# Attention scores of a grouped softmax: from one full-precision product to three products of high and low float32r parts

## The chip, the cores and the metric

The kernel runs on 1 core of one Trainium2 chip. The time is the device time of one execution in microseconds (us), median of 3 runs. The engines are PE (TensorE matmul), PEld (TensorE weight load), DVE (VectorE), ACT (ScalarE), POOL (GpSimd) and SP (SyncE, which issues the DMAs here).

## The reference

A two-layer decoder on x of shape (16, 56, 256) with a context of shape (16, 1500, 256): gated delta rule, context attention and routed swiglu in layer 0; feature attention, grouped cross attention and a routed lora MLP in layer 1. Only the grouped cross attention of layer 1 is touched. Cut to what matters, it computes, with 16 query heads, 4 key/value heads and a head dimension of 128:

```
q = rms_norm(x @ Wq)  in heads   (16 batches, 16 heads, 56, 128)
k = rms_norm(ctx @ Wk) in heads  (16 batches, 4 groups, 1500, 128)
v = ctx @ Wv                     (16 batches, 4 groups, 1500, 128)
p = softmax(q @ k.T * 128 ** -0.5)      # head h uses group h // 4
x = x + (p @ v) @ Wo
```

All inputs are float32.

## The kernel before

`grouped_attention` first runs `grouped_queries` (query projection and norm, written to `scratch_q` in DRAM), then `grouped_softmax`, which is the function that changes. The values `v` were written to `values_hbm` in earlier stages.

`grouped_softmax` works through 8 pairs of batches (`PAIRS`), so 16 batches. A batch has 8 steps (`HP`), here called h0 to h7; a step takes two heads of one batch (2 x 56 = 112 rows). Two steps share one of the four key groups. Every engine runs its own queue of instructions, and the order of each queue comes from one list of tasks, made by `plan` for a pair of batches; `pairs` runs it for the first pair, then in a hardware loop, then for the last pair. In a step the tasks are:

- `scores`: PE multiplies the queries of two heads (`qT`, 112 columns of weights) with the keys of the group (`kT`, 128 partitions x 1500) in three blocks of 500 columns into the three PSUM banks `ps_s`. The next step's `scores` must wait until the exponential of this step has read `ps_s` (`s.exped`). For h0 it also waits until the last keys of its batch are copied (`copied`).
- DVE takes the negated maximum of the 1500 scores (`negmax`), ACT the exponential and its sum (`exp`), DVE the reciprocal and the scaling (`norm`, in place in `prob`).
- `turn_probs`: PE transposes the step before's probabilities in three rounds of four tiles through two PSUM banks `ps_t`; ACT copies rounds 0 and 1 to `pT`, DVE round 2.
- `early_values` (even steps, 8 products) and `late_values` (odd steps, 4 products) multiply with the values of the two steps before; ACT copies the result to `oT`. Once in a pair, `project` multiplies with Wo.
- Between them the keys of the NEXT batch are made, tile by tile of 125 keys, 12 tiles in a batch, in the steps given by the table `TILES`: `make_keys` (PE, six products in float32r: the context in high and low parts `piece`, the weights in high and low parts `wk_split`, with `SPLIT_TERMS = ((0, 0), (0, 1), (1, 0))`), `square_keys` (ACT), `sum_keys` (DVE), then in the step after `scale_keys` (POOL takes the power -1/2, `krms`; DVE scales to `kn`), and `turn_keys` (PE transposes, ACT copies to `kT`). After every fourth tile POOL does a `split`: it rounds a raw piece of the context of 128 x 1000 to float32r and subtracts (`split_piece`, two POOL instructions).

A product in plain float32 shows in the trace as two MATMUL records, a product in float32r as one.

Ahead of the first step stands a prologue: the 12 key tiles of the first batch are made with nothing else to do. `val` holds the values of two batches, filled by one DMA per batch; `qT` holds the queries of two batches.

## Time and profile before

| | |
|---|---|
| median of 3 runs | 3584.17 us (3583.94 to 3584.92) |
| the profiled execution's own time | 3579.66 us |
| its span | 3577.8 us |
| PE busy | 3159.4 us, 88% of the span |
| PEld busy | 2261.2 us, 63% |
| DVE busy | 2068.8 us, 58% |
| ACT busy | 1187.6 us, 33% |
| POOL busy | 989.9 us, 28% |
| first and last score product | 2152.4 and 3373.9 us |

The span is the time from the first to the last instruction in the trace; the own time is the device time of that one execution. Busy PE is the time in which at least one matmul is in flight. The grouped softmax takes about 1290 us of the span.

### The profile page before, as it was taken

The numbers are of one execution on the slowest core, as the hardware profiler recorded it, in microseconds if no ns is written. First come the engines' busy times: TensorE is split into PE (matmuls) and PEld (weight loads), VectorE is DVE, ScalarE is ACT, GpSimd is POOL, SyncE is SP. The second block draws the span as 40 slices with busy tenths as digits, with TensorE's granted clock in tenths as the row PEclk, the third lists the DMA queues.
The fourth block names the chain that finished last, engine by engine and source line by source line (L and its number), as shares of the span: only waits on it lengthen the run. The fifth ranks groups of instructions, "written<-read, shape, count | busy, mean of one in ns | idle before, by whom it ended". The sixth has DMA issues, their size and how long they took to land. (4 is left out here: it accounts for less than half of the span.)

```text
span 3577.8 us, 45785 instructions
## 1 busy us (share of the span) xinstructions
PE 3159.4 (88%) x15160; PEld 2261.2 (63%) x15160; DVE 2068.8 (58%) x3047; ACT 1187.6 (33%) x2054; POOL 989.9 (28%) x839
## 2 busy tenths in 40 slices
PE   6899889989988979879977669999999999999868
PEld 4448546753854564479943336777777777777655
DVE  5755875677567652255558445655656565565451
ACT  3332333323233321122212234444444444444320
POOL 1304321431333130044206333332333233232010
PEclk8999999999999989889988889999999999999979
DMA  1250043015103416611026231211111121111010
GB/s 39 62 163 3 24 133 92 20 46 157 29 25 95 130 51 274 245 71 53 18 72 171 86 138 64 88 70 58 57 63 63 63 88 68 57 57 52 1 37 11
DMA packets 163101, 276.78 MB, mean 77 GB/s; under 512 B 82737, under 2 KB 110849, under 8 KB 156785
## 3 DMA queue, kind: packets, MB, share of 16 engines
q1 hardware_dynamic: 109168, 199.08, 16.4%
q10 hardware_dynamic: 53760, 75.52, 6.5%
q8 instruction: 94, 1.54, 0.2%
q14 instruction: 79, 0.64, 0.1%
HBM read 208.63 MB, written 65.93 MB: 77 GB/s over the span
## 5 line engine op out<-in xcount | busy, mean ns | idle before, releaser
L2099 POOL TENSOR_TENSOR gx_krms_sb<-gx_kmean_sb,minus_half_sb 125x4 f32<-125x4 f32 x192 | 193.5, 1008 | 835.3 <-DVE gx_kmean_sb L2124 835.3
L2001 PE MATMUL gx_ps_s<-gx_kT_sb,gx_qT_sb 128*112 128x500 f32 x768 | 346.8, 588 | 18.4 <-ACT gx_kT_sb L2052 14.8
L2031 PE MATMUL gx_ps_o<-gx_pT_sb,gx_val_sb 125*128 125x224 f32 x1536 | 316.3, 356 | 0.0
L2138 DVE TENSOR_REDUCE gx_negmax_sb<-gx_ps_s 112x1 f32<-112x1500 f32 x128 | 220.3, 1721 | 161.2 <-PE gx_ps_s L2001 161.1
L1979 PE MATMUL gx_ps_k<-ga_wk_sb,ga_piece_sb 128*125 128x512 f32 x1152 | 303.2, 410 | 6.6 <-PEq L1687 6.6
L2122 DVE TENSOR_REDUCE gx_kssq_sb<-gx_ksq_sb 125x4 f32<-125x512 f32 x192 | 131.6, 686 | 271.3 <-ACT gx_ksq_sb L2066 271.3
L2031 PEld LDWEIGHTS gx_ps_o<-gx_pT_sb,gx_val_sb 125*128 125x128 f32 x1536 | 281.2, 190 | 0.1
L472 PE MATMUL gv_psv<-gv_wv_sb,gv_vraw_sb 128*128 128x512 f32 x576 | 261.3, 602 | 15.9 <-ACT gv_vstage_sb L480 15.9
L381 DVE SCALAR_TENSOR_TENSOR gp_conv_sb<-gp_raw_sb,gp_w_sb,gp_conv_sb 128x896 f32<-128x896 f32 x192 | 242.0, 1266 | 39.3 <-ACT gp_conv_sb L369 34.7
L2016 PEld LDWEIGHTS gx_ps_t<-ident_sb,gx_prob_sb 112*125 112x125 f32 x1536 | 203.6, 189 | 85.6 <-issue 60.1
L303 PE MATMUL gp_proj<-xnT_sb,gp_w_sb 128*128 128x448 f32 x512 | 222.1, 580 | 34.1 <-DMA gp_w_sb<-gdn_w 27.2
L2057 ACT COPY gx_pT_sb<-gx_ps_t 125x448 f32<-125x448 f32 x256 | 124.1, 532 | 373.8 <-PE gx_ps_t L2016 373.8
L1979 PEld LDWEIGHTS gx_ps_k<-ga_wk_sb,ga_piece_sb 128*125 128x125 f32 x1152 | 210.2, 190 | 52.2 <-issue 7.9
L2001 PEld LDWEIGHTS gx_ps_s<-gx_kT_sb,gx_qT_sb 128*112 128x112 f32 x768 | 134.4, 177 | 159.1 <-issue 130.6
L2016 PE MATMUL gx_ps_t<-ident_sb,gx_prob_sb 112*125 112x112 f32 x1536 | 214.1, 276 | 13.7 <-ACT gx_pT_sb L2057 11.9
L2073 ACT ACTIVATE gx_prob_sb<-gx_ps_s,gx_negmax_sb 112x1500 f32<-112x1500 f32 x128 | 193.4, 1511 | 55.6 <-DVE gx_negmax_sb L2138 55.6
L472 PEld LDWEIGHTS gv_psv<-gv_wv_sb,gv_vraw_sb 128*128 128x128 f32 x576 | 110.3, 193 | 159.8 <-issue 115.9
L2066 ACT ACTIVATE gx_ksq_sb<-gx_ps_k 125x512 f32<-125x512 f32 x192 | 114.6, 597 | 194.3 <-PE gx_ps_k L1979 190.0
L1323 PE MATMUL sw_up<-rs_xs_sb,rs_ws_sb 128*128 128x448 f32 x768 | 161.8, 371 | 17.3 <-PEq L1249 15.6
L303 PEld LDWEIGHTS gp_proj<-xnT_sb,gp_w_sb 128*128 128x128 f32 x512 | 100.4, 203 | 119.8 <-issue 107.6
L1323 PEld LDWEIGHTS sw_up<-rs_xs_sb,rs_ws_sb 128*128 128x128 f32 x768 | 144.4, 190 | 32.6 <-issue 15.7
L2148 DVE TENSOR_SCALAR gx_prob_sb<-gx_prob_sb,gx_rtotal_sb 112x1500 f32<-112x1500 f32 x128 | 146.5, 1144 | 4.5
(288 smaller groups left out, 5687.6 us busy)
## 6 DMA issues: line engine op xcount, KB each, us to landing
gx_val_sb<-values_hbm SPq DMA_DIRECT2D x16, 3072.0 KB, 10.0
values_hbm<-gv_vstage_sb ACTq DMA_DIRECT2D x144, 256.0 KB, 2.4
ca_kv_sb<-c_ctx SPq DMA_DIRECT2D x16, 1536.0 KB, 10.6
ca_kvT_sb<-c_ctxT SPq DMA_DIRECT2D x16, 1500.0 KB, 14.3
ga_raw_sb<-x_ctxT SPq DMA_DIRECT2D x48, 500.0 KB, 3.4
gv_vraw_sb<-c_ctxT ACTq DMA_DIRECT2D x72, 256.0 KB, 3.2
rs_raw_sb<-s_w SPq DMA_DIRECT2D x8, 1536.0 KB, 6.4
values_hbm<-fm_vstage_sb ACTq DMA_DIRECT2D x36, 256.0 KB, 2.6
```

What stands on the lines that cost most here:

```text
L303: last = nc.tensor.matmul(proj[:, q % 4, 0:HALF], wt[h % 2][:, q // 2, c, :], k.xnT[:, c, (q % 2) * HALF:(q % 2 + 1) * HALF], start=(c == ...
L381: nc.vector.scalar_tensor_tensor(out=dst, in0=raw[:, tile, :, tap:tap + SEQ], scalar=wc[h % 2][:, tile, tap:tap + 1], in1=dst, op0=ALU.mul ...
L472: last = self.nc.tensor.matmul(self.ps[:, x % 2, :], self.raw[:, slot, c, x % 2 * KT:x % 2 * KT + 128], self.w[:, c, :], start=(c == 0), s ...
L1323: last = nc.tensor.matmul(up[:, (q % 2) * 2 + m, 0:HALF], w13[j][a][m][:, c, f * 128:(f + 1) * 128], k.xs[:, b, c, half * HALF:(half + 1) ...
L1979: last = nc.tensor.matmul(ps_k[0:KT, tile % 2, :], piece[:, slot, a, c, lo:lo + KT], wk[:, b, c, :], start=((c, a, b) == terms[0]), stop=( ...
L2001: last = nc.tensor.matmul(ps_s[0:PT, b, 0:KS], qT[:, j, 2 * h:2 * h + 2, :], kT[:, j, h // 2, b * KS:(b + 1) * KS], start=True, stop=True)
L2016: last = nc.tensor.transpose(ps_t[0:KT, bank, x * PT:(x + 1) * PT], prob[:, e % 2, (n * QT + x) * KT:(n * QT + x + 1) * KT], k.ident[0:PT, ...
L2031: last = nc.tensor.matmul(ps_o[:, 0, 0:2 * PT], val[0:KT, j, x, h // 2 * 128:(h // 2 + 1) * 128], pT[:, x], start=(x == 0), stop=(x == NKT ...
L2073: nc.scalar.activation(prob[:, e % 2, :].rearrange("q (b n) -> q b n", b=NKS), ps_s[0:PT, :, 0:KS], ACT.Exp, bias=negmax[:, e % 2:e % 2 + ...
L2099: nc.gpsimd.tensor_tensor(krms[:, tile % 2], kmean[:, tile % 2], k.minus_half[0:KT, 0:4], ALU.pow)\
L2138: nc.vector.tensor_reduce(negmax[:, e % 2:e % 2 + 1], ps_s[0:PT, :, 0:KS], AX.XY, ALU.max, negate=True).then_inc(s.negmax, 1)
L2148: nc.vector.tensor_scalar_mul(prob[:, e % 2, :], prob[:, e % 2, :], rtotal[:, e % 2:e % 2 + 1]).then_inc(s.probn, 1)
```

## The change

The scores are no longer one float32 product per block of 500 keys but three float32r products (high x high, high x low, low x high), 9 per step. The parts have to be made:

- ACT rounds the keys of the next group (128 x 1500) to float32r at the end of every even step (`high_keys`, into `khalf`), and POOL subtracts in the following odd step (`low_keys`). `khalf` has two slots; the scores of an even step wait for `low_keys` of their group (`s.k_low`) in place of the wait on `copied`.
- POOL makes the two parts of a batch's queries (128 x 896 each) in step h0 of the batch before (`halve_queries`, into `qhalf`); `scores` of h0 wait for it (`s.q_split`). In the prologue it does so ahead of its first `root`.
- `val` holds two groups of values of 128 columns each in place of two batches; SP loads each group by a DMA of its own (64 in place of 16, with rows of 512 bytes in place of 2048), behind a wait on `s.pv`. The raw context pieces and the queries are loaded between them.
- The table `TILES` becomes `[2, 2, 2, 2, 2, 2, 0, 0]`.

```diff
@@ -1802,7 +1802,7 @@
     HP = XH // 2
-    TILES = [2, 2, 1, 2, 2, 2, 1, 0]
+    TILES = [2, 2, 2, 2, 2, 2, 0, 0]
     FIRST = [sum(TILES[:h]) for h in range(HP + 1)]
     QT = 4
...
         kT = sb(nc, ctx, "gx_kT", [128, 2, XKV, CTX])
-        val = sb(nc, ctx, "gx_val", [128, 2, NKT, XKV * XD])
-        qT = sb(nc, ctx, "gx_qT", [128, 2, XH, SEQ])
+        khalf = sb(nc, ctx, "gx_khalf", [128, 2, 2, CTX], F32R)
+        val = sb(nc, ctx, "gx_val", [128, 2, NKT, XD])
+        qraw = sb(nc, ctx, "gx_qraw", [128, XH, SEQ])
+        qhalf = sb(nc, ctx, "gx_qhalf", [128, 2, 2, XH, SEQ], F32R)
         oT = sb(nc, ctx, "gx_oT", [128, XH, PT])
...
+                if h % 2 and not (last and j == 1 and h == HP - 1):
+                    tasks.append(("low_keys", e, (h // 2 + 1) % XKV, None, None))
+                if h == 0 and not (last and j == 1):
+                    tasks.append(("halve_queries", e, 0, None, None))
...
+                if h % 2 == 0 and not (last and j == 1 and h == HP - 2):
+                    tasks.append(("high_keys", e, (h // 2 + 1) % XKV, None, so_far()))
...
+        def slab(i, e, group):
+            following = group == 0
+            return (e // HP + following) % 2, 2 * XKV * i + XKV * (e // HP + following) + group
...
-            def load_values(batch, slot, used):
+            def load_values(batch, group, used):
                 if used is not None:
                     sp.wait_ge(s.pv, used)
-                sp.dma_start(val[:, slot], k.values_hbm[batch]).then_inc(s.val_in[slot], 16)
+                sp.dma_start(val[:, group % 2], k.values_hbm[batch][:, :, group * XD:(group + 1) * XD])\
+                    .then_inc(s.val_in[group % 2], 16)
+            def load_queries(i, j, split):
+                if split is not None:
+                    sp.wait_ge(s.q_split, split)
+                sp.dma_start(qraw[:], k.scratch_q[i, :, j]).then_inc(s.q_in, 16)
...
-                load_q(i, 1, None if first else 2 * HP * i)
-                for q in range(PIECES + 2, PIECES + 3 if last else 3 * PIECES + 2):
-                    load(2 * PIECES * i + q)
-                    if q == PIECES + 2:
-                        load_values(i * 2 + 1, 1, None if first else HP * i)
-                    if q == 2 * PIECES + 2:
-                        load_q(i + 1, 0, 2 * HP * i + HP)
-                        load_values(i * 2 + 2, 0, HP * i + HP // 2)
+                for j in range(2):
+                    for g in range(1, XKV + 1):
+                        batch, group = i * 2 + j + g // XKV, g % XKV
+                        if last and j == 1 and group == 0:
+                            continue
+                        load_values(batch, group, None if first and j == 0 and g == 1 else HP * i + XKV * j + g - 1)
+                        q = (j + 1) * PIECES + g + 1
+                        if g < XKV and not (last and (j == 1 or g > 1)):
+                            load(2 * PIECES * i + q)
+                        if g == 2 and not last:
+                            load_queries(i + 1, j, 2 * i + j + 2)
...
-                        pe.wait_ge(s.q_in[j], 16 * i + 16)
-                        for b in range(2):
-                            pe.wait_ge(copied[b], use[b])
+                        pe.wait_ge(s.q_split, 2 * i + j + 1)
+                    if h % 2 == 0:
+                        pe.wait_ge(s.k_low, HP * i + e // 2 + 1)
                     pe.wait_ge(s.exped, step)
                     for b in range(NKS):
-                        last = nc.tensor.matmul(ps_s[0:PT, b, 0:KS], qT[:, j, 2 * h:2 * h + 2, :],
-                                                kT[:, j, h // 2, b * KS:(b + 1) * KS], start=True, stop=True)
+                        for x, (of_q, of_k) in enumerate(SPLIT_TERMS):
+                            last = nc.tensor.matmul(ps_s[0:PT, b, 0:KS], qhalf[:, j, of_q, 2 * h:2 * h + 2, :],
+                                                    khalf[:, h // 2 % 2, of_k, b * KS:(b + 1) * KS],
+                                                    start=(x == 0), stop=(x == len(SPLIT_TERMS) - 1))
                     last.then_inc(s.scored, 1)
...
-                        if h == 0:
-                            pe.wait_ge(s.val_in[j], 16 * i + 16)
+                        pe.wait_ge(s.val_in[h // 2 % 2], 64 * i + 32 * (e // HP) + h // 4 * 16 + 16)
...
+            def high_keys(slot, count, group, step, copies):
+                if group == 0:
+                    for b in range(2):
+                        act.wait_ge(copied[b], copies[b])
+                if step is not None and not (isinstance(step, int) and step < 2):
+                    act.wait_ge(s.scored, step)
+                nc.scalar.copy(khalf[:, group % 2, 0], kT[:, slot, group]).then_inc(s.k_high, 1)
...
+            high_keys(0, 0, 0, None, (NKT // 2, NKT // 2))
...
+            def low_keys(slot, count, group):
+                pool.wait_ge(s.k_high, count + 1)
+                nc.gpsimd.tensor_tensor(khalf[:, group % 2, 1], kT[:, slot, group], khalf[:, group % 2, 0],
+                                        ALU.subtract).then_inc(s.k_low, 1)
+            def halve_queries(batch, slot, used):
+                pool.wait_ge(s.q_in, 16 * batch + 16)
+                if not (isinstance(used, int) and used == 0):
+                    pool.wait_ge(s.scored, used)
+                nc.gpsimd.tensor_tensor(qhalf[:, slot, 0], qraw[:], k.ones[:, 0:1].unsqueeze(2)
+                                        .broadcast_to([128, XH, SEQ]), ALU.mult).then_inc(s.q_high, 1)
+                pool.wait_ge(s.q_high, batch + 1)
+                nc.gpsimd.tensor_tensor(qhalf[:, slot, 1], qraw[:], qhalf[:, slot, 0], ALU.subtract)\
+                    .then_inc(s.q_split, 1)
...
+            halve_queries(0, 0, 0)
             for tile in range(NKT):
                 root(tile, tile)
                 if tile % QT == QT - 1:
                     split(tile // QT + 2, tile // QT % 2)
+            low_keys(0, 0, 0)
```

On PE, in the first pair of batches from h6's scores to the second batch's h0, these rows stand before. (`gx_ps_k` is a key tile being made, `gx_ps_t<-...kn` its transposition, `gx_ps_t<-...prob` the transposed probabilities, `gx_ps_o` the values product, `gx_ps_s` the scores; x counts the products.)

```order
L2001 MATMUL gx_ps_s<-gx_kT_sb,gx_qT_sb 112x500 x3
L2016 MATMUL gx_ps_t<-ident_sb,gx_prob_sb 125x112 x12
L2031 MATMUL gx_ps_o<-gx_pT_sb,gx_val_sb 128x224 x8
L1987 MATMUL gx_ps_t<-ident_sb,gx_kn_sb 128x125 x8
L1979 MATMUL gx_ps_k<-ga_wk_sb,ga_piece_sb 125x512 x6
L2001 MATMUL gx_ps_s<-gx_kT_sb,gx_qT_sb 112x500 x3
L2016 MATMUL gx_ps_t<-ident_sb,gx_prob_sb 125x112 x8
L2031 MATMUL gx_ps_o<-gx_pT_sb,gx_val_sb 128x224 x4
L2016 MATMUL gx_ps_t<-ident_sb,gx_prob_sb 125x112 x4
L1987 MATMUL gx_ps_t<-ident_sb,gx_kn_sb 128x125 x4
L2001 MATMUL gx_ps_s<-gx_kT_sb,gx_qT_sb 112x500 x3
L2016 MATMUL gx_ps_t<-ident_sb,gx_prob_sb 125x112 x12
```

And of the change:

```order
L2020 MATMUL gx_ps_s<-gx_khalf_sb,gx_qhalf_sb 112x500 x9
L2036 MATMUL gx_ps_t<-ident_sb,gx_prob_sb 125x112 x12
L2050 MATMUL gx_ps_o<-gx_pT_sb,gx_val_sb 128x224 x8
L2005 MATMUL gx_ps_t<-ident_sb,gx_kn_sb 128x125 x8
L2020 MATMUL gx_ps_s<-gx_khalf_sb,gx_qhalf_sb 112x500 x9
L2036 MATMUL gx_ps_t<-ident_sb,gx_prob_sb 125x112 x8
L2050 MATMUL gx_ps_o<-gx_pT_sb,gx_val_sb 128x224 x4
L2036 MATMUL gx_ps_t<-ident_sb,gx_prob_sb 125x112 x4
L2020 MATMUL gx_ps_s<-gx_khalf_sb,gx_qhalf_sb 112x500 x9
L2036 MATMUL gx_ps_t<-ident_sb,gx_prob_sb 125x112 x12
L2050 MATMUL gx_ps_o<-gx_pT_sb,gx_val_sb 128x224 x8
L1997 MATMUL gx_ps_k<-ga_wk_sb,ga_piece_sb 125x512 x12
```

The scores are 9 products in place of 3, and the key tiles of steps h6 and h7 have moved to earlier steps: h6 (the first scores row) makes none, h7 (the second) neither makes nor transposes one.

On ACT, from h5's exponential to h7's in the same batch, these rows stand before (`gx_kT` are the copies of transposed keys, `gx_ksq` the squares, `gx_pT` the copies of transposed probabilities):

```order
L2073 ACTIVATE gx_prob_sb,gx_total_sb<-gx_ps_s,gx_negmax_sb 112x1500
L2086 COPY gx_oT_sb<-gx_ps_o 128x4x56
L2052 COPY gx_kT_sb<-gx_ps_t 128x4x125 x2
L2066 ACTIVATE gx_ksq_sb<-gx_ps_k 125x512 x2
L2057 COPY gx_pT_sb<-gx_ps_t 125x4x112 x2
L2073 ACTIVATE gx_prob_sb,gx_total_sb<-gx_ps_s,gx_negmax_sb 112x1500
L2052 COPY gx_kT_sb<-gx_ps_t 128x4x125 x2
L2066 ACTIVATE gx_ksq_sb<-gx_ps_k 125x512
L2057 COPY gx_pT_sb<-gx_ps_t 125x4x112 x2
L2073 ACTIVATE gx_prob_sb,gx_total_sb<-gx_ps_s,gx_negmax_sb 112x1500
```

And of the change:

```order
L2092 ACTIVATE gx_prob_sb,gx_total_sb<-gx_ps_s,gx_negmax_sb 112x1500
L2107 COPY gx_oT_sb<-gx_ps_o 128x4x56
L2071 COPY gx_kT_sb<-gx_ps_t 128x4x125 x2
L2085 ACTIVATE gx_ksq_sb<-gx_ps_k 125x512 x2
L2076 COPY gx_pT_sb<-gx_ps_t 125x4x112 x2
L2092 ACTIVATE gx_prob_sb,gx_total_sb<-gx_ps_s,gx_negmax_sb 112x1500
L2071 COPY gx_kT_sb<-gx_ps_t 128x4x125 x2
L2116 CAST gx_khalf_sb<-gx_kT_sb 128x1500
L2076 COPY gx_pT_sb<-gx_ps_t 125x4x112 x2
L2092 ACTIVATE gx_prob_sb,gx_total_sb<-gx_ps_s,gx_negmax_sb 112x1500
```

The CAST of 1500 elements stands behind the key copies of h6 and ahead of the probability copies of h7; elsewhere it stands behind the squares of an even step.

On POOL, from the root of tile 4 of a batch to the next batch, these rows stand before (`gx_krms` is a root, `ga_piece` the two instructions of a split):

```order
L2099 TENSOR_TENSOR gx_krms_sb<-gx_kmean_sb,minus_half_sb 125x4 x5
L1675 TENSOR_TENSOR ga_piece_sb<-ga_raw_sb,ones_sb 128x1000
L1678 TENSOR_TENSOR ga_piece_sb<-ga_raw_sb,ga_piece_sb 128x1000
L2099 TENSOR_TENSOR gx_krms_sb<-gx_kmean_sb,minus_half_sb 125x4 x3
L1675 TENSOR_TENSOR ga_piece_sb<-ga_raw_sb,ones_sb 128x1000
L1678 TENSOR_TENSOR ga_piece_sb<-ga_raw_sb,ga_piece_sb 128x1000
L2099 TENSOR_TENSOR gx_krms_sb<-gx_kmean_sb,minus_half_sb 125x4 x4
```

And of the change, from the roots of h5 to the next batch's h2:

```order
L2129 TENSOR_TENSOR gx_krms_sb<-gx_kmean_sb,minus_half_sb 125x4 x2
L2149 TENSOR_TENSOR gx_khalf_sb<-gx_kT_sb,gx_khalf_sb 128x1500
L2129 TENSOR_TENSOR gx_krms_sb<-gx_kmean_sb,minus_half_sb 125x4 x2
L1675 TENSOR_TENSOR ga_piece_sb<-ga_raw_sb,ones_sb 128x1000
L1678 TENSOR_TENSOR ga_piece_sb<-ga_raw_sb,ga_piece_sb 128x1000
L2149 TENSOR_TENSOR gx_khalf_sb<-gx_kT_sb,gx_khalf_sb 128x1500
L2156 TENSOR_TENSOR gx_qhalf_sb<-gx_qraw_sb,ones_sb 128x896
L2159 TENSOR_TENSOR gx_qhalf_sb<-gx_qraw_sb,gx_qhalf_sb 128x896
L2129 TENSOR_TENSOR gx_krms_sb<-gx_kmean_sb,minus_half_sb 125x4 x2
L2149 TENSOR_TENSOR gx_khalf_sb<-gx_kT_sb,gx_khalf_sb 128x1500
L2129 TENSOR_TENSOR gx_krms_sb<-gx_kmean_sb,minus_half_sb 125x4 x2
```

Before, the two splits shown are those of h5 and h7. In the change splits stand in even steps, the subtractions of keys (128x1500) in odd steps, and the two instructions for the queries (128x896) at the start of a batch.

## Rows read from the trace of the kernel before

**Rows 1.** One batch: length, busy PE, PEld, DVE, ACT, POOL, granted clock, DMA.

```profile
2540.86:2615.61 74.75, 72.42 (x360) 55.87 (x360) 46.10 (x69) 34.93 (x60) 24.39 (x19) 1.00 0.21 75
```

**Rows 2.** Timeline of PE (start, length, work), score products of h0 to h7.

```profile
2540.86 2.76 PE L2001 MATMUL gx_ps_s<-gx_kT_sb,gx_qT_sb 128*112 128x500 f32 x6 [0.99 <-ACT gx_kT_sb L2052]
...
2551.03 2.68 PE L2001 MATMUL gx_ps_s<-gx_kT_sb,gx_qT_sb 128*112 128x500 f32 x6
...
2578.60 2.68 PE L2001 MATMUL gx_ps_s<-gx_kT_sb,gx_qT_sb 128*112 128x500 f32 x6
...
2589.60 2.68 PE L2001 MATMUL gx_ps_s<-gx_kT_sb,gx_qT_sb 128*112 128x500 f32 x6
...
2599.16 2.68 PE L2001 MATMUL gx_ps_s<-gx_kT_sb,gx_qT_sb 128*112 128x500 f32 x6
...
2608.78 2.68 PE L2001 MATMUL gx_ps_s<-gx_kT_sb,gx_qT_sb 128*112 128x500 f32 x6
...
2615.61 2.77 PE L2001 MATMUL gx_ps_s<-gx_kT_sb,gx_qT_sb 128*112 128x500 f32 x6 [0.92 <-ACT gx_kT_sb L2052]
```

**Rows 3.** Timeline of PE, around the last key tile made and in the last batch.

```profile
3315.20 1.64 PE L1979 MATMUL gx_ps_k<-ga_wk_sb,ga_piece_sb 128*125 128x512 f32 x6
3316.67 2.68 PE L2001 MATMUL gx_ps_s<-gx_kT_sb,gx_qT_sb 128*112 128x500 f32 x6
...
3331.13 2.68 PE L2001 MATMUL gx_ps_s<-gx_kT_sb,gx_qT_sb 128*112 128x500 f32 x6
3333.65 1.02 PE L2016 MATMUL gx_ps_t<-ident_sb,gx_prob_sb 112*125 112x112 f32 x8
...
3337.26 2.77 PE L2001 MATMUL gx_ps_s<-gx_kT_sb,gx_qT_sb 128*112 128x500 f32 x6 [0.63 <-ACT gx_prob_sb L2073]
```

**Rows 4.** Timeline of all engines around the start of one odd step.

```profile
2511.79 1.06 ACT L2052 COPY gx_kT_sb<-gx_ps_t 128x500 f32<-128x500 f32 x2 [1.91 <-PE gx_ps_t L1987]
...
2511.94 3.01 PE L1979 MATMUL gx_ps_k<-ga_wk_sb,ga_piece_sb 128*125 128x512 f32 x12
...
2514.78 2.67 PE L2001 MATMUL gx_ps_s<-gx_kT_sb,gx_qT_sb 128*112 128x500 f32 x6
...
2514.98 0.60 ACT L2066 ACTIVATE gx_ksq_sb<-gx_ps_k 125x512 f32<-125x512 f32 x1 [0.79 <-PE gx_ps_k L1979]
...
2516.58 1.01 POOL L2099 TENSOR_TENSOR gx_krms_sb<-gx_kmean_sb,minus_half_sb 125x4 f32<-125x4 f32 x1 [0.37 <-DVE gx_kmean_sb L2124]
...
2517.92 0.97 ACT L2057 COPY gx_pT_sb<-gx_ps_t 125x448 f32<-125x448 f32 x2 [2.34 <-PE gx_ps_t L2016]
```

**Rows 5.** Groups by line and shape on ACT and POOL (busy, mean ns).

```profile
L1745 ACT CAST ga_wk_sb<-gq_wraw_sb 128x1024 fp32r<-128x1024 f32 x1 | 1.0, 1045 | 0.0
...
L1678 POOL TENSOR_TENSOR ga_piece_sb<-ga_raw_sb,ga_piece_sb 128x1000 fp32r<-128x1000 f32 x48 | 111.6, 2324 | 3.8
L1675 POOL TENSOR_TENSOR ga_piece_sb<-ga_raw_sb,ones_sb 128x1000 fp32r<-128x1000 f32 x48 | 88.9, 1852 | 11.0 <-DMA ga_raw_sb<-x_ctxT 11.0
...
L1424 POOL TENSOR_TENSOR rs_ws_sb<-rs_raw_sb,rs_ws_sb 128x2048 fp32r<-128x2048 f32 x1 | 4.5, 4496 | 2.4 <-ACT rs_ws_sb L1417 2.4
```

**Rows 6.** The scaling of the probabilities: duration ns min/median/max, first and last start.

```profile
L2148 DVE TENSOR_SCALAR gx_prob_sb<-gx_prob_sb,gx_rtotal_sb x128: 1000/1002/1525, 2161.3 to 3378.2; 112x1500 f32<-112x1500 f32 x128
```

**Rows 7.** The prologue: DMA of queries, POOL timeline, first score product.

```profile
2105.96 0.42 SPq L1938 DMA_DIRECT2D gx_qT_sb<-scratch_q  x1
...
DMA to landing us min/median/max: 3.1/3.8/6.2
...
2110.14 1.01 POOL L2099 TENSOR_TENSOR gx_krms_sb<-gx_kmean_sb,minus_half_sb 125x4 f32<-125x4 f32 x1 [12.90 <-DVE gx_kmean_sb L2124]
...
2151.64 2.29 POOL L1678 TENSOR_TENSOR ga_piece_sb<-ga_raw_sb,ga_piece_sb 128x1000 fp32r<-128x1000 f32 x1
...
L2001 PE MATMUL gx_ps_s<-gx_kT_sb,gx_qT_sb x768: 580/582/1147, 2152.4 to 3373.9; 128*112 128x500 f32 x192
```

**Rows 8.** DMA issues of the page (KB each, us to landing), values.

```profile
gx_val_sb<-values_hbm SPq DMA_DIRECT2D x16, 3072.0 KB, 10.0
```

More of the change, by code:

```diff
@@ L2077, in task @@
                     square(key_tile(i, e, n)[1], n)
+                elif kind == "high_keys":
+                    high_keys(*slab(i, e, n), n, step, use)
                 elif kind == "turn_keys":
```

18 lines of the change are left out of this document (10 added, 8 removed).

## The prediction

> **What bounds the kernel now.** I read three views, in this order. The table of stretches says that in one batch of the stage PE has a matmul in flight in 72.42 of 74.75 us at a granted clock of 1.00, that is the upper of the two levels, 2.4 GHz, and every other engine is far below that [rows 1]. So PE's queue sets the time here, and a microsecond taken from it is a microsecond gained, except where PE waits. The PE timeline then gives the eight steps as distances between the starts of the score products: h0 10.17, h4 11.00, h5 9.56, h6 9.62, h7 6.83 us; only ahead of h0 does PE wait, 0.9 to 1.0 us, for ACT's last key copy [rows 2]. The last batch, which makes no keys, shows what stands behind PE: its bare odd step takes 6.13 us from scores to scores and ends in a wait of 0.63 us for ACT's exponential [rows 3]. That is the chain scores, maximum, exponential, next scores, since there is one set of score banks. No step can be shorter than it.
>
> **The scores on PE.** Before, a step's scores take 3333.65 - 3331.13 = 2.52 us [rows 3]. After, they are nine float32r products of 500 columns. The nearest rows are the key tiles, float32r with 512 columns: 12 products take 2514.78 - 2511.94 = 2.84 us [rows 4], 6 take 3316.67 - 3315.20 = 1.47 us [rows 3]. The difference gives 1.37 / 6 = 0.228 us for each, and 0.10 us once per run, where a run follows plain float32 work. For 500 columns I take 0.228 x 500 / 512 = 0.223 us: nine take 2.01 us. A step saves 0.51 us where its scores follow a key tile (h1 to h6), 0.41 us elsewhere. Bounds: at worst 0.228 each (2.05 us), at best the pure stream of columns at 2.4 GHz, 0.208 each (1.87 us).
>
> The Trainium skill (TensorE: Matmul & The Clock Gate, section "Wait — 56ns, not 53.3ns?") has warm back-to-back matmuls start every N / 2.4 GHz plus 2.5 ns, 215.7 ns at 512 columns. This trace shows 228 ns for float32r in this kernel. By the page's rule the nine products would take 1.90 us, and the sum would come out 12 us lower.
>
> **Keys spread anew.** Twelve tiles are made per batch as before, now two in each of h0 to h5. I build the new batch from steps that exist. h0: 10.17 - 0.41 = 9.76. h1, h3, h5 are odd steps with two tiles turned and two made, like h5 of before: 9.56 - 0.51 = 9.05 each. h2, h4 are like h4: 11.00 - 0.51 = 10.49 each. h6 makes no tile: 9.62 - 1.47 - 0.51 = 7.64 [rows 2, 3].
>
> h7 has only scores, transposes and the short values product. The chain of the exponential would allow 6.13 - 0.41 = 5.72 us. But h0's scores also wait for the low keys. Counted from h7's first score product, the copies of the last two key tiles end as they do behind the transposes of [rows 4]: 2511.79 + 1.06 - 2511.94 = 0.91 us. ACT's CAST of 1500 elements costs 1045 ns x 1500 / 1024 = 1.53 us at most [rows 5]. POOL's subtraction of 1500: from 2324 ns at 1000 and 4496 ns at 2048 elements, 2324 + 500 x 2.07 = 3360 ns [rows 5]. With 0.1 us for two signals: 0.91 + 1.53 + 3.36 + 0.1 = 5.90 us. So h7 takes 5.90 and PE waits about 1.0 us at its end, as it does before h0 today.
>
> Sum of the batch: 9.76 + 3 x 9.05 + 2 x 10.49 + 7.64 + 5.90 = 71.43 against 74.75 (2615.61 - 2540.86): 3.32 us gained. There are 15 batches that make keys: 49.8 us. The last one gains 8 x 0.41 = 3.3 us, even in its odd steps, because the chain behind PE begins with the scores. Together 53.1 us.
>
> **The work added elsewhere, costed at nothing.** ACT's CAST in h0, h2, h4 stands behind the second square, which ends 2514.98 + 0.60 - 2514.78 = 0.80 us into the next step; it is over at 2.33 at the latest. What is queued behind it is the first probability copy, which starts 3.14 us into the step today [rows 4] and 2.63 after. The cover is 0.3 us; if the CAST were longer by more, PE would wait for the transposes' banks, one for one. In odd steps POOL's second root ends 2516.58 + 1.01 - 2514.78 = 2.81 us into the step [rows 4], the subtraction at 6.2 us, and the scores that need it start at 9.05: 2.8 us of cover. Splits now stand in even steps only; two instructions of 1.85 and 2.32 us [rows 5] from 2.8 to 7.0 us, with the next roots 3 us later. The queries' two parts (1.66 + 2.08 us by [rows 5] x 0.896) are wanted a whole batch later.
>
> The values come by four loads of a quarter each; a group is free one step and a half after its last use and wanted two steps after that, about 20 us; even the whole batch's load lands in 10.0 us [rows 8]. Rows of 512 bytes can be slower, but not so as to use that up. The raw pieces wait behind the values in SP's queue: each is sent after the late values of h1, h3, h5 and wanted by the split in the step after; half a step, some 4 us, is left and what the split feeds is wanted two steps on.
>
> **The prologue, paid once.** POOL now prepares the first queries before its first root. They are requested at 2105.96, land 3.8 us later, and take 1.66 + 2.08 us and two signals: 2113.7. The root was taken at 2110.14 [rows 7]; the chain of the twelve tiles is serial, so all of it moves by 3.6 us. At the end the low keys stand behind the last split: 2151.64 + 2.29 + 3.36 + 0.1 = 2157.4, where the first scores started at 2152.4 [rows 7]: 5.0 us. Together 8.6 us (6 to 12, since the landing ranges from 3.1 to 6.2 us).
>
> **Sum.** 53.1 - 8.6 = 44.5 us. The profiled execution took 3579.66 us (its span of 3577.8 and 1.9 us around it): 3535.2 us. The median of the runs is 4.5 us above the profiled one, so 3539.7, say 3540 us.
>
> **Rival 1, faster than the rows say (0.12).** The products stream as the columns do at the granted 2.4 GHz, 0.208 us each, so a step's take 1.87 us. The 0.14 us more counts in h0 to h6 of 15 batches and in the 8 steps of the last, 113 steps: 15.8 us more, 3524 us. Against it stand the runs of 12 and 6 key products at 0.228 [rows 3, 4]. It is nearly what the rule of the Trainium skill cited above would give.
>
> **Rival 2, the halves of the keys come late (0.17).** h7 hangs on a chain of two helpers with no cover left. If VectorE and GpSimd slow each other, it grows. A scaling of the probabilities takes 1000 ns alone and up to 1525 [rows 6]; if the subtraction stretched by the same half, 3.36 would become 5.1, h7 1.7 us longer in 15 batches: 26 us less gain, 3565 us. For it: both read SBUF in the same microseconds. Against: in h7 the maximum and the copies read PSUM, and the scaling falls outside the subtraction.
>
> **Rival 3, slower than before (0.05).** GpSimd's work shuts VectorE's scaling out altogether. In h0 it runs against the queries' parts, which start with the step and end at 3.9 us. Shut out until then, the scaling of 1.0 us ends at 4.9 instead of 1.3, and the transposes that need it could have started at 2.1: 2.8 us of stall in 15 batches, 42 us, and the gain of 44.5 is gone. From 3.0 us per batch on it decides the sign; the subtractions of h1, h3, h5 would add to it. Against: the longest of 128 scalings is 1525 ns [rows 6], though splits of 4.2 us ran beside some; with 1525 it ends at 1.8 us, still covered.
>
> The Trainium skill (GPSIMD Engine Reference, section 4.1) says of elementwise work "Elementwise add/mul/max on a tile": use VectorE, GpSimd being about twice as slow for two inputs, and its key points name contention over the SBUF interfaces. The trace agrees as to the contention (1525 against 1000 ns); the rule speaks against this change, and rivals 2 and 3 are what it would cost.
>
> **How the numbers follow.** The forecast has 0.66, with a range of its own of 3526 to 3552: 2.05 us of scores per step costs 4.5 us, half of rival 1 gives 8, the prologue is good for 3 either way, and a stall of 0.5 us per batch costs 7.5. The rivals have 0.12, 0.17 and 0.05. A measurement of this kernel tells about 0.2%, 7 us, from no change. The range of 3522 to 3562 takes in rival 1 and the cheaper half of rival 2. Slower by more than 7 us: 0.05 (rival 3 and worse); within 7 us: 0.04 (its edge and the worst of rival 2); faster: 0.91.
>
> **What would show it.** Nine MATMUL records of the scores over some 2.0 us, h4 at 10.5 us and h7 at 5.9 us with PE waiting for the low keys (or at 5.7 for the exponential); CASTs of 1.4 to 1.5 us and subtractions of 3.4 us; probability copies that start 2.6 us into an odd step; first scores some 8.6 us later after the stage's start. Wrong would be: score products at another distance than 0.223 us; a PE wait for low keys in steps other than h0; a scaling above 1.6 us; waits for values or for a raw piece.

## The result, and the profile after

The kernel after takes 3564.09 us (median of 5 runs, 3563.01 to 3574.18), the kernel before beside it 3584.47 us (5 runs): the ratio is 0.9947, 95% interval 0.9931 to 0.9963. That is 20.4 us less where 44.5 were forecast, and outside the range of 3522 to 3562 us. The profiled executions, 3579.66 and 3563.88 us, lie 15.8 us apart.

The page of the kernel after begins so (busy time, share of the span, instructions):

```profile
span 3561.6 us, 47051 instructions
...
PE 3119.4 (88%) x15544; PEld 2341.2 (66%) x15544; DVE 2114.2 (59%) x3047; ACT 1276.6 (36%) x2118; POOL 1270.9 (36%) x935
```

PE lost 40 us of work (3159.4 before), but the span only 16.2. The PE timeline of one batch answers to [rows 2] and [rows 3] (start, length, work; in brackets the wait and who ended it):

```profile
3158.31 2.28 PE L2020 MATMUL gx_ps_s<-gx_khalf_sb,gx_qhalf_sb 128*112 128x500 f32 x9 [0.84 <-POOL gx_khalf_sb L2149]
3168.35 2.19 PE L2020 MATMUL gx_ps_s<-gx_khalf_sb,gx_qhalf_sb 128*112 128x500 f32 x9
3177.37 2.19 PE L2020 MATMUL gx_ps_s<-gx_khalf_sb,gx_qhalf_sb 128*112 128x500 f32 x9
...
3216.27 2.19 PE L2020 MATMUL gx_ps_s<-gx_khalf_sb,gx_qhalf_sb 128*112 128x500 f32 x9
3223.85 2.29 PE L2020 MATMUL gx_ps_s<-gx_khalf_sb,gx_qhalf_sb 128*112 128x500 f32 x9
3229.79 1.58 PE L2020 MATMUL gx_ps_s<-gx_khalf_sb,gx_qhalf_sb 128*112 128x500 f32 x6 [0.83 <-POOL gx_khalf_sb L2149]
```

This batch is almost the forecast one: h0 10.04 us (9.76 forecast), h1 9.02 (9.05), h6 7.58 (7.64), h7 5.94 (5.90) with a wait of 0.83 for the low keys, 71.48 in all (71.43). But not every batch is like it. The table of stretches, cut at the first score products of batches, answers to [rows 1] (length, busy PE, PEld, DVE, ACT, POOL, granted clock, DMA):

```profile
2460.79:2542.79 82.00, 77.44 (x417) 66.90 (x417) 47.50 (x70) 40.48 (x64) 40.93 (x25) 0.98 0.19 61
2542.79:2616.06 73.27, 68.93 (x384) 59.78 (x385) 52.29 (x69) 40.50 (x64) 44.00 (x26) 1.00 0.25 77
2616.06:2696.06 80.00, 77.06 (x416) 66.34 (x417) 46.92 (x70) 40.48 (x64) 40.47 (x24) 0.98 0.19 60
3158.31:3229.79 71.48, 68.94 (x384) 59.82 (x385) 48.45 (x69) 40.50 (x64) 43.06 (x25) 1.00 0.23 73
```

The first and third of these hold the projection as well, and last 78.5 to 78.9 us where nothing disturbs them. Batches that end a pair take 72.6 to 73.3 us for 71.5, those that begin one 80.0 to 82.0. All the excess lies around one point, the end of a pair. The timeline of all engines there:

```profile
2608.33 2.29 PE L2020 MATMUL gx_ps_s<-gx_khalf_sb,gx_qhalf_sb 128*112 128x500 f32 x9
...
2610.79 3.37 POOL L2149 TENSOR_TENSOR gx_khalf_sb<-gx_kT_sb,gx_khalf_sb 128x1500 fp32r<-128x1500 f32 x1 [2.17 <-ACT gx_khalf_sb L2116]
...
2612.84 0.59 PE L2036 MATMUL gx_ps_t<-ident_sb,gx_prob_sb 112*125 112x112 f32 x4
2613.19 0.57 SPq L1951 DMA_DIRECT2D gx_val_sb<-values_hbm  x1
...
2616.06 3.12 PE L2020 MATMUL gx_ps_s<-gx_khalf_sb,gx_qhalf_sb 128*112 128x500 f32 x8 [2.63 <-issue]
2619.65 0.58 PE L2020 MATMUL gx_ps_s<-gx_khalf_sb,gx_qhalf_sb 128*112 128x500 f32 x1 [0.47 <-issue]
...
2620.03 1.08 PE L2036 MATMUL gx_ps_t<-ident_sb,gx_prob_sb 112*125 112x112 f32 x8
```

The low keys are ready at 2610.79 + 3.37 = 2614.16, yet the scores start at 2616.06, after a wait called issue, one that no semaphore in the trace explains, and then their nine products take 4.0 us instead of 2.1. This happens at five places, the ends of pairs 2 to 6, where PE's hardware loop branches back. Against the undisturbed steps h7 is 1.27, 1.78, 1.17, 1.17 and 1.19 us too long, and the h0 behind it 3.5, 1.5, 3.3, 3.2 and 2.4: 20.5 us together.

The mean clock of 0.98 in that table hides a part of this. Windows cut more finely at the same boundary (length, busy PE, granted clock, DMA) show it:

```profile
2613.00:2616.00 3.00, 0.43 (x5) 1.00 0.47 140
2617.00:2620.00 3.00, 2.53 (x7) 0.50 0.10 25
2621.00:2624.00 3.00, 2.81 (x17) 1.00 0.02 5
```

PE is idle, and just behind that the granted clock is 0.50, the lower of the two levels (1.2 GHz), before it is 1.00 again. At all five boundaries such a stretch lies behind PE's idle time; at the undisturbed boundaries of this kernel, and at the boundaries between batches of the kernel before, there is none. So the 20.5 us have three parts: 6.6 us by which h7 is longer, while PE waits 2.0 to 2.6 us where it waits 0.83 otherwise; 6.8 us of a second wait called issue, ahead of the ninth score product of h0 (0.5 to 2.1 us each); and the remaining 7 us of h0, work at the lower clock (an estimate, by subtraction).

What lies there and nowhere before is a row in the DMA view. For the pair of batches from 2460 to 2616 us (packets, MB, share of 16 engines):

```profile
q1 hardware_dynamic: 14301, 10.66, 22.0%
q8 instruction: 9, 0.15, 0.4%
```

In the same stretch the kernel before has no row of an instruction queue at all. One of the packets falls in 2613 to 2615 us, where PE goes idle, and one in 2617 to 2619, ahead of the ninth product (the row of the queue in each of the two windows):

```profile
q8 instruction: 1, 0.02, 3.0%
q8 instruction: 1, 0.02, 3.4%
```

The first of them starts at 2613.35, and the scores start 2.71 us later. At the other four places the scores start 2.70 to 2.75 us after the start of such a packet too.

From the first to the last score product the stage's body takes 3355.5 - 2166.7 = 1188.8 us, against 3373.9 - 2152.4 = 1221.5 [rows 7]: 32.7 us gained of 53.1 forecast, and 20.4 missing, which is the stalls.

### The profile page after: what moved, and what is told of

It is laid out like the page before. It is cut to its first block and busy times, and to the rows that moved or that the text cites. A ratio compares the mean times of both kernels' runs of the same rounds, so it can differ in the third digit from the quotient of the medians.

```text
span 3561.6 us, 47051 instructions
## 1 busy us (share of the span) xinstructions
PE 3119.4 (88%) x15544; PEld 2341.2 (66%) x15544; DVE 2114.2 (59%) x3047; ACT 1276.6 (36%) x2118; POOL 1270.9 (36%) x935
## 3 DMA queue, kind: packets, MB, share of 16 engines
q8 instruction: 137, 2.24, 0.3%
## 5 line engine op out<-in xcount | busy, mean ns | idle before, releaser
L2020 PE MATMUL gx_ps_s<-gx_khalf_sb,gx_qhalf_sb 128*112 128x500 f32 x1152 | 292.3, 398 | 34.6 <-issue 23.4
L2020 PEld LDWEIGHTS gx_ps_s<-gx_khalf_sb,gx_qhalf_sb 128*112 128x112 f32 x1152 | 201.6, 177 | 88.7 <-issue 23.4
L2149 POOL TENSOR_TENSOR gx_khalf_sb<-gx_kT_sb,gx_khalf_sb 128x1500 fp32r<-128x1500 f32 x64 | 216.2, 3379 | 67.5 <-ACT gx_khalf_sb L2116 67.5
L2036 PE MATMUL gx_ps_t<-ident_sb,gx_prob_sb 112*125 112x112 f32 x1536 | 217.1, 278 | 14.2 <-ACT gx_pT_sb L2076 11.5
L2200 DVE TENSOR_SCALAR gx_prob_sb<-gx_prob_sb,gx_rtotal_sb 112x1500 f32<-112x1500 f32 x128 | 193.4, 1511 | 4.5
## 6 DMA issues: line engine op xcount, KB each, us to landing
ca_kv_sb<-c_ctx SPq DMA_DIRECT2D x16, 1536.0 KB, 10.7
```

The source lines that it names most:

```text
L2020: last = nc.tensor.matmul(ps_s[0:PT, b, 0:KS], qhalf[:, j, of_q, 2 * h:2 * h + 2, :], khalf[:, h // 2 % 2, of_k, b * KS:(b + 1) * KS], sta ...
L2036: last = nc.tensor.transpose(ps_t[0:KT, bank, x * PT:(x + 1) * PT], prob[:, e % 2, (n * QT + x) * KT:(n * QT + x + 1) * KT], k.ident[0:PT, ...
L2149: nc.gpsimd.tensor_tensor(khalf[:, group % 2, 1], kT[:, slot, group], khalf[:, group % 2, 0], ALU.subtract).then_inc(s.k_low, 1)
L2200: nc.vector.tensor_scalar_mul(prob[:, e % 2, :], prob[:, e % 2, :], rtotal[:, e % 2:e % 2 + 1]).then_inc(s.probn, 1)
```

## The experiments

The expectations speak of theories by letters. A: at the branch back PE must fetch its instructions anew, and the load of the next batch's values stands in the way. B: PE's instructions are too many, or used too quickly, for the fetch, whatever the DMAs do. C: the code of PE's loop is too long to stay in the engine, so each branch back fetches it anew. D: the fetch is too slow for so many instructions, branch or not. Each kernel was timed beside the kernel before on its chip (medians 3587.4 to 3589.6 us there, 3584.5 beside the kernel after), so kernels of different experiments are compared by their ratios and by steps of their traces, not by their medians. Experiments 5 and 6 were run once each, and they are read for their steps and packets, not for their times.

**1. The values load of the next batch later.** It waits for the first scores of that batch instead of the last use of its place.

```diff
-                if used is not None:
+                if isinstance(used, tuple):
+                    sp.wait_ge(s.scored, used[0])
+                elif used is not None:
                     sp.wait_ge(s.pv, used)
...
-                        load_values(batch, group, None if first and j == 0 and g == 1 else HP * i + XKV * j + g - 1)
+                        used = None if first and j == 0 and g == 1 else HP * i + XKV * j + g - 1
+                        load_values(batch, group, (2 * HP * i + HP * (j + 1) + 1,) if group == 0 else used)
```

> The changed kernel, with one edit on SP: the load of the next batch's first group of values is sent when the first scores of that batch are done, no longer behind the late values of h7. Theory A (at the loop's back-branch PE has to fetch its instructions anew, and the values' load, 1500 rows of 512 bytes over 5.1 us, stands in the way): the stalls called issue at the five back-branches go (1.2 to 1.8 us at the end of h7 and 1.5 to 3.5 us in h0 each, 20.5 us together); h7 is 5.95 and h0 10.05 to 10.1 us in all pairs, and the time falls by 18 to 20 us to about 3544 us. Theory B (PE's instructions are now too many or too quickly used for the fetch, whatever the DMAs do): the five stalls stay and the time stays at 3564 us within 3. If the stalls only move into h0 or h1, where the load now runs, A holds in part.

Measured: 3558.78 us, ratio 0.9920 (0.9907 to 0.9932). The timeline of PE at the same boundary:

```profile
2609.22 2.29 PE L2023 MATMUL gx_ps_s<-gx_khalf_sb,gx_qhalf_sb 128*112 128x500 f32 x9
...
2616.87 3.84 PE L2023 MATMUL gx_ps_s<-gx_khalf_sb,gx_qhalf_sb 128*112 128x500 f32 x9 [2.55 <-issue]
```

h7 is still 7.65 us, with a wait of 2.55 us called issue, though no values load is under way; h0 shrinks to 10.5 to 11.5. Of 20.5 us of stalls 12.0 stay, between what A and B forecast. So the load makes the stall longer, by 8.5 us in all, but is not what makes it. The second packet shows how: it starts 0.3 to 0.4 us after the first score product at each of the five boundaries, against 1.0 to 2.0 us in the kernel after, where the load's own packets run at that moment. The granted clock is at its lower level behind three of the five stalls; there h0 takes 11.2 to 11.5 us, at the other two 10.5 and 10.8.

**2. The kernel before with such a load.** 768 KB in rows of 512 bytes at each pair's end, here from DRAM to DRAM and used by nobody.

```diff
+    sp.wait_ge(s.pv, HP * i + HP - 1)
+    sp.dma_start(extra[i], k.values_hbm[i * 2 + 2][:, :, 0:XD]).then_inc(s.extra_in, 16)
```

> The kernel before, with one load added per pair on SP: 768 KB of values in rows of 512 bytes, from DRAM to DRAM and used by nobody, sent behind the late values of the last step of each pair, where the changed kernel sends its own. Theory A: PE stalls at the five back-branches as in the changed kernel, 2 to 5 us each (about 1 us of each hides in the wait for the key copy that is there anyway): 10 to 20 us slower than before. Theory B: no stall, within 2 us of before.

Measured: 3587.86 us, ratio 0.9996 (0.9985 to 1.0007); h7 6.84 and h0 10.16 us at every boundary (each within 0.02), no instruction packets. Such a load alone does nothing: A falls in so far as it lets any loop fetch anew. What it says of the load standing in the way was not put to the test here, since nothing is fetched; experiment 1 shows that part.

**3. Two products instead of three.** The product of the queries' low parts with the keys' high parts is left out, all transfers stay.

```diff
-    for x, (of_q, of_k) in enumerate(SPLIT_TERMS):
+    for x, (of_q, of_k) in enumerate(SPLIT_TERMS[:2]):
...
-                start=(x == 0), stop=(x == len(SPLIT_TERMS) - 1))
+                start=(x == 0), stop=(x == 1))
```

> The changed kernel without the third product of the scores (queries low times keys high is left out, so that part of the computation is missing): 6 products per step, as many PE instructions as the kernel before has in its scores. A step with 3 products fewer is 0.67 us shorter (0.223 each) in h0 to h6, h7 stays at about 5.9 because it waits for the low keys: 71.5 us per batch become 66.8. Theory A: the stalls at the five back-branches stay, at least 15 us together; time about 3564 - 75 = 3489 us. Theory B: they go or halve; about 3475 us.

Measured: 3468.82 us, ratio 0.9676 (0.9660 to 0.9692). A batch takes 66.72 us, 4.76 less than an undisturbed one of the kernel after. The time is 6 us under the 3475 of theory B, because all five stalls are gone. There is no stall at any boundary, and in the DMA view of the loop no instruction queue:

```profile
q1 hardware_dynamic: 13568, 10.28, 21.1%
issues: line engine op xcount, KB each, median us to landing
gx_val_sb<-values_hbm SPq DMA_DIRECT2D x9, 768.0 KB, 5.1
```

The transfers are those of the kernel after. What differs is PE's work and the length of its code: the loop has 743 instructions of PE instead of 791 (counted in the program's order, without the waits on semaphores).

**4. PE's loop written out.** The kernel after, with the pairs of PE's queue in straight code; the other engines keep their loops.

```diff
-    with eng.Fori(0, PAIRS - 2) as i:
-        run(i + 1, plan(False, False))
+    for i in range(PAIRS - 2):
+        run(i + 1, plan(False, False))
```

> The changed kernel with PE's hardware loop over the six middle pairs written out as straight code; all other engines keep their loops. In the trace of the changed kernel the instruction queue moves 0.15 MB in every pass of the loop (9 packets), in the kernel before and in the kernel with two terms none at all. Theory C (the loop's code on PE has grown past what the chip keeps, so each back-branch fetches it anew and PE stands until the first of it has come): without a back-branch nothing is missed; the five stalls go wholly, h7 is 5.95 and h0 10.05 in all pairs, 20 us less than the changed kernel. Theory D (the fetch itself is too slow for this many instructions): the code is fetched all the time, and PE's waits called issue get more, spread over the stage; no gain, or a loss.

Measured: 3554.96 us, ratio 0.9910 (0.9892 to 0.9928): 32.5 us under the kernel before of its chip, where the kernel after is 20.4 under its own, so 12 us are gained where 20 were expected. From first to last scores the trace is 14.9 us shorter than that of the kernel after. PE at the boundary, then the DMA view of one pair:

```profile
2612.96 2.29 PE L2024 MATMUL gx_ps_s<-gx_khalf_sb,gx_qhalf_sb 128*112 128x500 f32 x9
2618.90 2.26 PE L2024 MATMUL gx_ps_s<-gx_khalf_sb,gx_qhalf_sb 128*112 128x500 f32 x9 [0.83 <-POOL gx_khalf_sb L2153]
```

```profile
q1 hardware_dynamic: 13568, 10.28, 20.9%
q8 instruction: 6, 0.10, 0.3%
```

The same work with the same transfers and no stall: h7 is 5.94 us, the wait has a name again, and the granted clock stays at 1.00. Straight code is fetched too, 6 packets a pair, but ahead of its use; only the branch back makes PE wait for it. Theory C holds. Straight code has a price of its own: each step is some 0.07 us longer than in the loop (7.65 against 7.58, 9.08 against 9.02, 10.50 against 10.43 us), about 5 us over the loop, which is what is missing of the 20. This also holds for the kernel before (9.60 outside its loop, 9.52 inside). Why is open.

The Trainium skill (Runtime: NRT & Kernel Launch, section "Instruction fetch mechanics") says that an engine's instruction memory is refilled in blocks of 16 KiB, running ahead in sequence, and that a taken branch to a target it does not hold must wait for a fetch. The trace agrees: 2.24 MB in 137 packets (16.4 KB each) for the whole kernel, and the stall at the branch. The same section gives TensorE 128 KiB and also says that only two blocks are held. Neither fits this case as it stands: the code of one pair fills 6 packets, some 98 KB, and is fetched anew though that is under 128 KiB, while a loop not much shorter ran without fetching, far above two blocks.

**5. Where the limit lies.** First the kernel before with two tiny products of 8 columns more per step, then the kernel after without that third product in odd steps.

```diff
+    for b in range(2):
+        nc.tensor.matmul(ps_s[0:PT, b, 0:8], qT[:, j, 2 * h:2 * h + 2, :],
+                         kT[:, j, h // 2, b * KS:b * KS + 8], start=True, stop=True)
```

> The kernel before with two needless score products of 8 columns per step, whose results the full products overwrite: PE's loop has 128 more matmul and weight-load records per pair, 1632 in place of 1504 (the changed kernel has 1600). Each step gets dearer by the same 0.4 to 1.0 us. Theory C: on top of that the five back-branches show a wait called issue that other boundaries don't, at least 1 us beyond the key copy's, and the instruction queue moves about 0.15 MB per pass. Theory D or chance: the loop boundaries look like the boundary within a pair, and the queue moves nothing.

Measured: 3634.40 us, no stall and no fetching: the expectation was missed. It rested on a wrong count. A plain float32 product leaves two records in the trace but is one instruction, so this loop has 719 instructions, fewer than the 743 of experiment 3.

```diff
+    terms = SPLIT_TERMS[:2] if h % 2 else SPLIT_TERMS
-    for x, (of_q, of_k) in enumerate(SPLIT_TERMS):
+    for x, (of_q, of_k) in enumerate(terms):
...
-                start=(x == 0), stop=(x == len(SPLIT_TERMS) - 1))
+                start=(x == 0), stop=(x == len(terms) - 1))
```

> The changed kernel with the third product of the scores left out in odd steps only (that part of the computation is missing there): 1552 records per pair, halfway between the kernel with two terms (1504, no fetching) and the changed one (1600, fetching). It halves the place of the threshold. Theory C allows either, all or nothing: 0.15 MB per pass and stalls at all five back-branches, or none of both. Theory D: something in between, stalls of about half the size.

Measured: 3524.09 us, with the fetching and the stalls back at 767 instructions (the DMA view of the pair):

```profile
q8 instruction: 10, 0.16, 0.4%
```

h7 at the ends of pairs is 6.7 to 7.2 us for 5.95. The h0 behind it is longer at two of the five places only (12.3 and 11.2 us for 9.7), the two at which the granted clock falls to 0.50. So between 743 and 767 it goes from nothing to the whole code fetched at each turn.

**6. The kernel before past that limit.** Six tiny products per step, 783 instructions.

```diff
+    for x in range(6):
+        nc.tensor.matmul(ps_s[0:PT, x % 2, 0:8], qT[:, j, 2 * h:2 * h + 2, :],
+                         kT[:, j, h // 2, 0:8], start=True, stop=True)
```

> The kernel before, with six needless plain float32 products of 8 columns ahead of each step's scores (what they write is overwritten by the scores). The earlier run with two of them added fewer instructions than I had counted: its loop on PE has 719 rows of the program's order, under the 743 of the kernel with two products, which fetched nothing. This one has 783, between the 767 that fetched and the 791 of the kernel after; its DMAs are those of the kernel before. Theory C (the loop's code on PE is too long, and is fetched anew at each turn): traffic of instructions inside the loop, some 9 packets and 0.15 MB per pair of batches, where the kernel before has none, and at the ends of pairs 2 to 6 a longer h7 or h0 with PE waiting called issue, by 1 to 4 us each, part of which may hide in the 0.9 us that PE waits there anyway. Rival (it is the new data transfers or the float32r form, not the length): no traffic, h7 and h0 at the ends of the pairs as in other batches. Each step grows by some 0.5 to 1 us for the added products in either case, so the time is 3640 to 3700 us and says nothing.

Measured: 3775.95 us, above the expected 3640 to 3700, since the tiny products cost 1.2 us a step and the granted clock falls to 0.50 at many boundaries, also at some where nothing is fetched (h0 is 13.0 us there for 11.3, so h0 is no sign of the stall in this kernel, and h7 is); but the fetching is there, 8 packets and 0.13 MB in the same stretch, and so is the stall. PE at the end of a pair:

```profile
2507.16 2.75 PE L2004 MATMUL gx_ps_s<-gx_kT_sb,gx_qT_sb 128*112 128x500 f32 x6
...
2516.69 1.32 PE L2001 MATMUL gx_ps_s<-gx_kT_sb,gx_qT_sb 128*112 128x8 f32 x12 [3.53 <-issue]
2517.86 4.45 PE L2004 MATMUL gx_ps_s<-gx_kT_sb,gx_qT_sb 128*112 128x500 f32 x6
```

h7 takes 10.2 to 10.7 us at the ends of pairs 2 to 6, 8.0 to 8.2 elsewhere. Again the scores start 2.9 to 3.2 us after a packet of the queue. The kernel before, with its own transfers and plain float32 products, stalls as soon as its code is long enough. With experiment 4 this shows the cause from both sides.

**7. The prologue.** On top of experiment 1, GpSimd takes the keys' roots first; it rounds the first queries behind the root of tile 4, subtracts behind that of tile 5, and makes the low keys ahead of the last split.

```diff
-    halve_queries(0, 0, 0)
     for tile in range(NKT):
         root(tile, tile)
+        if tile == 4:
+            round_queries(0, 0, 0)
+        if tile == 5:
+            subtract_queries(0, 0)
+        if tile == NKT - 1:
+            low_keys(0, 0, 0)
...
-    low_keys(0, 0, 0)
```

> As the late load of values, and in the prologue POOL rounds the first queries after the root of tile 4 and subtracts after that of tile 5, in gaps of 2.2 us, and makes the first low keys ahead of the last split. The prologue (first key product to first scores) is 58.4 us in the changed kernel, 46.8 before. If its terms are the 5.3 us that the first root is late, 1.3 us in the middle and 5.0 us at the end, the first two go nearly and the end loses 1.2 us: 50 to 52 us, 6 to 8 us less than the late load alone: about 3537 us. Whatever the theory of the back-branch, this adds to it.

Measured: 3550.64 us, ratio 0.9896 (0.9883 to 0.9909), 8.1 us less than experiment 1, as expected; the 3537 us had counted on experiment 1 coming to 3544. From the first key product to the first scores it takes 51.2 us; in the kernel after 2166.7 - 2108.3 = 58.4, in the kernel before 2152.4 - 2105.6 = 46.8.

**8. Both, and PE's loop written out.** The edits of 4 and 7 together.

> The prologue kernel (late values load, queries' parts in POOL's gaps, low keys ahead of the last split) with PE's loop written out. Theory C: its stalls at the back-branch, 12 us together, go: about 12 us less than it, some 50 us (1.4%) less than the kernel before. Theory D: no gain over it.

Measured: 3548.44 us, ratio 0.9894 (0.9876 to 0.9912). By the ratios it is no faster than experiment 7, where 12 us less were expected. The trace has no stall left, so the 12 us are gone, but some 5 went to the longer steps of straight code, 1.5 to one step of the first batch (h1 11.1 us for 9.6, at the lower granted clock), 2.1 to a longer prologue, and the stage began 3.0 us later for reasons outside of it.

**9. The queries' halves out of h0.** GpSimd rounds the queries at the end of its work in h1 and subtracts in h3, on top of experiment 7, and on top of 8.

```diff
-    if h == 0 and not (last and j == 1):
-        tasks.append(("halve_queries", e, 0, None, None))
+    if h in (1, 3) and not (last and j == 1):
+        tasks.append(("round_queries" if h == 1 else "subtract_queries", e, 0, None, None))
```

> As the kernel with the earlier values load and the shorter prologue, but GpSimd rounds the next batch's queries at the end of its work in h1 and subtracts in h3, instead of both at the start of h0. My reading: in h0 VectorE's scaling takes 2.3 us beside GpSimd's work on the queries, so that PE's transposes wait for it and h0 takes 10.04 instead of the forecast 9.76 us. If so, h0 falls to 9.75 in all batches that make keys, 15 x 0.28 = 4.2 us, and the time comes to 3546 to 3547 us; the scalings of h0 take about 1.0 us. Rival: h0 is longer for another reason (the two queues of helpers, or what follows the low keys), then h0 stays 10.0 and the time 3550 to 3551. Second rival: GpSimd's work spills from h1 into h2 and stretches the scaling or the splits there, and what h0 gains h2 and h4 lose.

> The same move of the queries on top of the kernel whose PE loop is written out (3548.4 us). No stall at the ends of pairs, so every batch should show it: h0 from 10.1 to 9.8 us, 15 x 0.28 = 4.2 us, about 3544 us. If h0 is longer for another reason, 3548.

Measured: 3548.64 us, ratio 0.9883 (0.9865 to 0.9901), and 3538.05 us, ratio 0.9855 (0.9837 to 0.9873). VectorE and GpSimd at the start of h0 in experiment 8:

```profile
2612.62 2.36 DVE L2217 TENSOR_SCALAR gx_prob_sb<-gx_prob_sb,gx_rtotal_sb 112x1500 f32<-112x1500 f32 x1
...
2612.50 1.69 POOL L2167 TENSOR_TENSOR gx_qhalf_sb<-gx_qraw_sb,ones_sb 128x896 fp32r<-128x896 f32 x1
2614.26 2.66 POOL L2172 TENSOR_TENSOR gx_qhalf_sb<-gx_qraw_sb,gx_qhalf_sb 128x896 fp32r<-128x896 f32 x1
```

and with the queries moved on top of it:

```profile
2605.66 1.00 DVE L2215 TENSOR_SCALAR gx_prob_sb<-gx_prob_sb,gx_rtotal_sb 112x1500 f32<-112x1500 f32 x1
```

Beside GpSimd the scaling takes 2.36 us, alone 1.00. h0 falls from 10.10 - 10.14 to 9.70 - 9.76 us, 0.39 us in 15 batches; from first to last score product it is 1168.6 us against 1174.4, the 5.8 us this makes. In the loop version it is 1175.4 against 1179.1, 3.7 us; at the five back-branches h0 is 10.5 to 11.3 us in both. The profiled execution is 11.5 us shorter in one and 0.8 longer in the other, mostly for where the stage begins in unchanged code: 3.3 us earlier in one, 6.1 later in the other. So the gain of h0 is shown by the steps; in the loop version the two ratios, 0.9896 and 0.9883, do not tell it from nothing. The last kernel is the fastest: 1.45% under the kernel before.

## Why the prediction was wrong

**The step that failed** is the sum itself: "Sum of the batch ... There are 15 batches that make keys: 49.8 us" takes all of them to be alike. No term stood there for the branch back of PE's hardware loop. The change puts nine float32r products per step where three plain ones stood, one instruction each, 96 more in the loop's 16 steps; with the rest it has 791 for 687. The forecast priced their time, not their length as code. That the loop's code is fetched anew at each turn is shown by experiments 3 to 6; it costs 20.5 us here, 12.0 of it by itself and 8.5 because the values load meets it (experiment 1). Some 7 of the 20.5 are no waiting for code but work at the lower granted clock behind that wait; the forecast took the clock of 1.00 of [rows 1] for the whole stage. No rival named any of it: the rivals were helpers that come late. The 53.1 us of the stage less 20.5 is 32.6; measured are 32.7. That they agree to 0.1 us is in part luck: the first batch gained 4.5 us for the forecast 3.3, since its h0 spent 5 us at the lower clock before and 3 us after, and most of the others gained up to 0.4 less.

**The scores: right in sum.** In the last batch the timeline of PE has them bare, as [rows 3] before:

```profile
3334.07 2.27 PE L2020 MATMUL gx_ps_s<-gx_khalf_sb,gx_qhalf_sb 128*112 128x500 f32 x9 [0.72 <-ACT gx_prob_sb L2092]
3336.18 1.02 PE L2036 MATMUL gx_ps_t<-ident_sb,gx_prob_sb 112*125 112x112 f32 x8
```

From scores to transposes it is 2.11 us, the forecast 2.01 and the 0.10 once. An undisturbed batch is 71.48 us for 71.43, and the last one gained 3.28 us for 3.3. The forecast had 0.41 us for each of its steps, though, from a single step of before. In fact scores to transposes falls from 2.60 to 2.11 us in its even steps and from 2.52 to 2.21 in its odd ones, and the even steps gained 0.65 us each, the odd ones 0.22: two errors that cancel. Why is open. Rival 1, products at 0.208 us each, did not happen: with it the undisturbed batch would be 1.0 us shorter.

**h0: mis-sized by 0.28 us, the scaling.** "With 1525 it ends at 1.8 us, still covered" took the longest scaling of before as the bound. It takes 2.34 us at 2542.76 beside GpSimd's queries, and PE's transposes, wanted 2.12 us after the first score product, start after 2.36. It is rival 3's mechanism at a tenth of its price: 15 x 0.28 = 4.2 us by the forecast's step, 5.8 by experiment 9. In the batch's sum it did not show, because h1 to h6 were 0.03 to 0.07 us shorter each than forecast: again two errors that cancel.

**h7 and the low keys: right.** The group of the scalings' durations, then of the subtraction:

```profile
L2200 DVE TENSOR_SCALAR gx_prob_sb<-gx_prob_sb,gx_rtotal_sb x128: 1000/1140/2914, 2173.9 to 3359.5; 112x1500 f32<-112x1500 f32 x128
...
L2149 POOL TENSOR_TENSOR gx_khalf_sb<-gx_kT_sb,gx_khalf_sb x64: 3341/3374/3451, 2163.2 to 3341.1; 128x1500 fp32r<-128x1500 f32 x64
```

The subtraction was forecast at 3.36 us and the CAST at 1.53 at most (1.44 measured). Rival 2 fell: the subtraction was never stretched. It is the scaling that stretches, up to 2.91 us, mostly in steps where it is covered. Nowhere but in h0 did PE wait for low keys.

**The prologue: mis-sized by 3.0 us.** The timelines of SP and POOL answer to [rows 7]:

```profile
2108.65 0.42 SPq L1957 DMA_DIRECT2D gx_qraw_sb<-scratch_q  x1
...
2114.38 1.68 POOL L2156 TENSOR_TENSOR gx_qhalf_sb<-gx_qraw_sb,ones_sb 128x896 fp32r<-128x896 f32 x1 [14.45 <-DMA gx_qraw_sb<-scratch_q]
...
2118.17 1.01 POOL L2129 TENSOR_TENSOR gx_krms_sb<-gx_kmean_sb,minus_half_sb 125x4 f32<-125x4 f32 x1
...
2163.24 3.34 POOL L2149 TENSOR_TENSOR gx_khalf_sb<-gx_kT_sb,gx_khalf_sb 128x1500 fp32r<-128x1500 f32 x1
```

The queries landed after 5.7 us, not 3.8, so the first root is 5.3 us late for 3.6; 1.3 us were lost between the tiles; the end costs the 5.0 forecast. It is 11.6 us for 8.6, at the edge of the range of 6 to 12.

**What is left.** Between the profiled executions 28.7 us are missing of 44.5: 20.4 in the batches, 3.0 in the prologue, and 2.7 ahead of the stage and 2.2 behind it, in code that the change does not touch and that differs so much from one execution to the next in other kernels here too.
